# Two attention layers on eight cores: the last part issued tile by tile, with an order of its own for each engine

**Profile.** One profiled execution on the slowest core, in us unless ns is written; L12 is line 12 of the kernel. 1 busy time (PEld: TensorE's weight loads), 2 busy tenths in 40 slices (PEclk: granted clock), 3 DMA queues, 4 the chain that ended last, 5 costly groups with the idle time before them and its releaser, 6 DMA issues.

```text
span 184.5 us, 3476 instructions; the slowest of 8 cores (183.1 to 184.5 us)
## 1 busy us (share of the span) xinstructions
PE 172.1 (93%) x1161; PEld 102.8 (56%) x1165; DVE 113.9 (62%) x247; ACT 102.3 (55%) x196; POOL 37.6 (20%) x70
## 2 busy tenths in 40 slices
PE   7999899999997999999899999998989989799992
PEld 2567566646525556355554444454438656386992
DVE  5436668756673596887968889600625397454840
ACT  3054228776886656244668878799930268241710
POOL 7100010222054020000000000194902820014000
PEclk9999999999999999999999999999999999999999
DMA  5576930000000004473433944200000000000001
GB/s 117 151 159 174 242 119 4 4 7 4 5 11 12 0 2 145 113 147 110 113 60 73 280 169 147 82 5 0 4 0 0 0 0 4 0 0 0 4 7 52
DMA packets 7912, 11.64 MB, mean 63 GB/s; under 512 B 504, under 2 KB 5048, under 8 KB 7896
## 3 DMA queue, kind: packets, MB, share of 16 engines
q1 hardware_dynamic: 7896, 11.43, 23.5%
HBM read 9.36 MB, written 1.84 MB: 61 GB/s over the span
## 4 chain that ended last, share of the span: by engine, by line
PE 70%; DVE 19%; ACT 5%; issue 4%; DMA 1%; DVEq 0%; ACTq 0%
PE PS L766 11%; PE PS L562 10%; DVE na_half L973 8%; PE PS L777 8%; PE PS L567 5%; PE PS L728 5%; PE PS L646 4%; PE PS L685 4%; PE PS L716 3%; PE PS L696 3%; PE PS L627 3%; PE PS L634 3%; PE PS L669 3%; DVE parts L926 3%; PE PS L572 2%
## 5 line engine op out<-in xcount | busy, mean ns | idle before, releaser
L973 DVE TENSOR_REDUCE na_half<-PS 128x2 f32<-128x1024 f32 x32 | 38.7, 1223 | 5.4 <-PE PS L685 5.1
L898 ACT ACTIVATE prob<-PS 128x512 f32<-128x512 f32 x64 | 34.3, 596 | 6.7 <-PE PS L728 6.4
L766 PE MATMUL PS<-prob,Vst 128*32 128x256 f32 (+2 forms) x352 | 30.9, 429 | 1.6 <-DVE prob L951 0.9
L646 PE MATMUL PS<-parts,selects 128*128 128x512 f32 (+2 forms) x80 | 20.2, 380 | 0.6 <-DVE parts L926 0.6
L1120 POOL CAST mp<-na 128x16 fp32r<-128x16 f32 (+1 forms) x12 | 2.3, 194 | 86.5 <-issue 41.3
L818 ACT ACTIVATE parts<-PS,first 128x512 fp32r<-128x512 f32 (+2 forms) x12 | 7.1, 591 | 21.5 <-PE PS L562 21.5
L896 ACT ACTIVATE prob<-PS 77x512 f32<-77x512 f32 x32 | 17.5, 588 | 2.3 <-PE PS L716 1.8
L777 PE MATMUL PS<-quiet 128*128 128x512 bf16 x53 | 15.8, 433 | 1.5 <-DVE quiet L1011 1.2
L728 PE MATMUL PS<-Qh,QK 64*128 64x256 f32 x128 | 16.1, 328 | 0.6 <-issue 0.5
L728 PEld LDWEIGHTS PS<-Qh,QK 64*128 64x128 f32 x128 | 9.8, 185 | 12.2 <-ACT prob L898 7.9
L926 DVE SCALAR_TENSOR_TENSOR parts<-PS,first,parts 128x512 fp32r<-128x512 f32 (+2 forms) x12 | 7.6, 629 | 14.3 <-ACT parts L818 14.3
(11 more groups left out here) (99 smaller groups left out, 265.9 us busy)
## 6 DMA issues: line engine op xcount, KB each, us to landing
k_rows<-parts SPq DMA_DIRECT2D x6, 256.0 KB
QK<-k_rows SPq DMA_DIRECT2D x4, 384.0 KB, 5.8
late<-in_late SPq DMA_DIRECT2D x5, 256.0 KB, 4.2
xT<-in_xT SPq DMA_DIRECT2D x2, 512.0 KB, 6.0
X<-in_x SPq DMA_DIRECT2D x2, 512.0 KB, 6.2
xT<-in_w SPq DMA_DIRECT2D x2, 512.0 KB, 7.6
normedT<-in_w SPq DMA_DIRECT2D x1, 1024.0 KB, 6.8
w_sa<-in_saw SPq DMA_DIRECT2D x1, 768.0 KB, 9.0
```

Of the source, the lines that this page charges most:

```text
L646: ins = mm(ps[:, j * count:(j + 1) * count], sel(first_pair + j, which), parts[:, n % CHUNKS, part, 0:count], start=(part == 0), stop=(par ...
L766: ins = mm(out, weight, moving, start=(kt == 0), stop=(k != 1 or kt == KT - 1))
L898: ins = act_fn(prob1[:, u % PROBS1, n:QUAD:2, :], ps.rearrange("p (h t) -> p h t", h=2), ACT.Exp, scale=SCALE)
L973: return vec.tensor_reduce(na_half[:, g % 2, tb, :, n, tile], ps.rearrange("p (s k) -> p s k", s=2), AX.X, ALU.max, negate=True)
```

**Old kernel.**

| quantity | value |
|---|---|
| time, median of 3 runs | 186.5 us (186.4 to 186.62) |
| the profiled execution's own time | 186.28 us |
| its span, slowest core (all cores 183.1 to 184.5) | 184.5 us |
| PE busy | 172.1 us, 93% |
| DVE busy | 113.9 us, 62% |
| ACT busy | 102.3 us, 55% |
| granted TensorE clock, mean of each core | 0.997 to 1.000 |
| filler matmuls (L777) | 53, 15.8 us |
| chain that ended last, by engine | PE 70%, DVE 19%, ACT 5%, issue 4% |

**Reference program.**

```python
def _L1_xattn_ref(queries, context, ...):          # queries: output of a first cross attention
    qn = layernorm(queries, ln1_g, ln1_b)
    q, k, v = jnp.split(qn @ sa_in_w.T + sa_in_b, 3, axis=-1)
    sa = merge_heads(attention(split_heads(q), split_heads(k), split_heads(v)))
    x = queries + (sa @ sa_out_w.T + sa_out_b)
    xn = layernorm(x, ln2_g, ln2_b)
    cq = split_heads(xn @ cq_w.T + cq_b)
    ck = split_heads(context @ ck_w.T + ck_b)
    cv = split_heads(context @ cv_w.T + cv_b)
    ca = merge_heads(attention(cq, ck, cv))
    x = x + (ca @ co_w.T + co_b)
    xn = layernorm(x, ln3_g, ln3_b)
    h = jax.nn.gelu(xn @ w1.T + b1, approximate=False)
    return x + (h @ w2.T + b2)
```

**Modification.** The last part leaves `make_plan` and gets four lists, one for each engine, with items by tile. The chunk-0 transposes of `ta1` and their product `o1a` come ahead of the last quad's; the residual X enters the projection's sum as a product with the identity (`res`); statistics (`bn`, `mv`) and `norm` read that sum in PSUM, and ScalarE copies it to X (`xcopy`). GpSimd adds the next bias after that copy. `s2` makes two quads at once from 64 rows each, and its maximum, subtraction and exponential run over 616 columns; `pv2` runs by tile and by halves of the quads. `bvec` items stand where filler stood, and filler drops from 41 matmuls in the last part to 13. The diff, cut:

```diff
     more = {**{5 + n: [("fetch", "late", n)] for n in range(5)},
             11: [("fetch", "w1", 0)], 12: [("fetch", "w1", 1)], 13: [("fetch", "w2")], 20: [("v2",)], 21: [("split1", 0)], 22: [("split1", 1), ("k2", 0)],
-            23: [("k2", 1)], 28: [("mask", 0), ("split2", 0)], 29: [("mask", 1), ("split2", 1)]}
+            23: [("k2", 1)], 27: [("ta1", 0, 0)], 28: [("mask", 0), ("split2", 0), ("ta1", 0, 1)], 29: [("mask", 1), ("split2", 1)]}
...
-    plan += [("pv1", UNITS1 - 1), ("warm", "out1", 3), ("out1", NQUAD - 1), ("warm", "ta1", 3)]
-    plan += [("ta1", c) for c in range(KC)] + [("warm", "o1", 3)]
-    for n, name in ((1, "o1"), (2, "o2")):
-        for i in range(OT):
-            plan += [(name, i), ("stats", n, i, i + 1), ("rstd", n, i, i + 1)]
-        plan += [("norm", n, 0, OT)] + ([("gelu",)] if n == 2 else [("split2", 2), ("split2", 3)])
-        plan += [("bvec", f) for f in range(FC // 2 * (n - 1), FC // 2 * n)]
-        plan += [("warm", f"t{n + 1}", 8)] + [(f"t{n + 1}", c) for c in range(KC)] + [("warm", f"t{n + 1}b", 4)]
-        if n == 1:
-
-            steps = [(g, i) for g in range(NQUAD) for i in range(OT)]
-            plan += [("q2", 0), ("q2", 1)]
-            for m in range(len(steps) + LAG2):
-                plan += [("s2", *steps[m])] if m < len(steps) else []
-                plan += [("tp2", *steps[m - LAG2])] if m >= LAG2 else []
-                plan += [("pv2", 0)] if m == LAG2 + len(steps) // 2 + 1 else []
-            plan += [("pv2", 1), ("out2", 0), ("warm", "out2", 2), ("out2", 1)]
-            plan += [("warm", "ta2", 3)] + [("ta2", c) for c in range(KC)] + [("warm", "o2", 3)]
-    plan += [("up", f) for f in range(FC)] + [("down", i) for i in range(OT)]
     return plan
 
 
-PLAN = make_plan()
+BODY = make_plan()
+
+
+def by_tile(kind, *rest):
+    return [(kind, *rest, c) for c in range(KC)]
+
+
+def tensor_tail():
+
+    plan = [("pv1", UNITS1 - 1), ("res", 1, 0), ("warm", "out1", 1), ("out1", NQUAD - 1), ("o1a", 0), ("res", 1, 1)]
+    plan += [("ta1", 1, 0), ("ta1", 1, 1), ("o1a", 1), ("o1", 0), ("o1", 1)] + [("bvec", f) for f in range(4)]
+    plan += [("warm", "t2", 1)] + by_tile("t2", 0) + [("bvec", 4)] + by_tile("t2", 1) + by_tile("q2", 0)
+    plan += [("q2", 1, 0), ("s2", 0, 0), ("q2", 1, 1), ("s2", 0, 1), ("warm", "s2", 3)]
+    plan += [("s2", 1, 0)] + by_tile("tp2", 0, 0) + [("s2", 1, 1)] + by_tile("tp2", 0, 1) + [("pv2", 0, 0)] + by_tile("tp2", 1, 0)
+    plan += [("pv2", 0, 1)] + by_tile("tp2", 1, 1) + [("out2", 0), ("pv2", 1, 0), ("pv2", 1, 1), ("res", 2, 0)]
+    plan += by_tile("ta2", 0) + [("out2", 1), ("warm", "o2", 1), ("o2", 0), ("res", 2, 1)] + by_tile("ta2", 1)
+    plan += [("warm", "o2b", 2), ("o2", 1)] + [("bvec", f) for f in range(5, FC)]
+    plan += by_tile("t3", 0) + [("warm", "t3", 2)] + by_tile("t3", 1) + [("warm", "up", 3)]
+    return plan + [("up", f) for f in range(FC)] + [("down", i) for i in range(OT)]
+
+
+def scalar_tail():
+
+    plan = [("pv1", UNITS1 - 1), ("ta1", 1, 0), ("xcopy", 1, 0), ("xcopy", 1, 1), ("t2", 0, 0), ("t2", 1, 0)]
+    plan += [("q2", 0, 0), ("q2", 1, 0), ("q2", 1, 1), ("exp2", 0, 0), ("exp2", 0, 1)] + by_tile("tp2", 0, 0)
+    plan += [("exp2", 1, 0)] + by_tile("tp2", 0, 1) + [("exp2", 1, 1)] + by_tile("tp2", 1, 0) + [("tp2", 1, 1, 0)]
+    plan += [("pv2", 1, 1), ("ta2", 0, 0), ("ta2", 1, 0), ("gelu",), ("xcopy", 2, 0), ("xcopy", 2, 1)]
+    return plan + by_tile("t3", 0) + by_tile("t3", 1) + [("up", f) for f in range(FC)]
+
+
+def vector_tail():
+
+    def norms(n):
+        return [("bn", n, 0), ("mv", n, 0), ("bn", n, 1), ("mv", n, 1), ("norm", n, 0, 1), ("norm", n, 1, 2)]
+
+    plan = [("out1", NQUAD - 1), ("ta1", 1, 1)] + norms(1) + [("t2", 0, 1), ("bvec", 4), ("t2", 1, 1), ("q2", 0, 1)]
+    plan += [("s2", 0, 0), ("s2", 0, 1), ("s2", 1, 0), ("s2", 1, 1), ("pv2", 0, 1), ("tp2", 1, 1, 1), ("out2", 0), ("ta2", 0, 1)]
+    plan += [("out2", 1), ("ta2", 1, 1)] + norms(2) + by_tile("t3", 0) + [("bvec", FC - 1)] + by_tile("t3", 1)
+    return plan + [("up", f) for f in range(FC)] + [("down", i) for i in range(OT)]
+
+
+def pool_tail():
+
+    plan = [("rstd", 1, 0, 1), ("rstd", 1, 1, 2), ("bias", 1, 0), ("bias", 1, 1), ("split2", 2), ("split2", 3)]
+    return plan + [("rstd", 2, 0, 1), ("rstd", 2, 1, 2), ("bias", 2, 0), ("bias", 2, 1)]
+
+
+PLAN = BODY + tensor_tail()
+ACT_PLAN, DVE_PLAN, POOL_PLAN = BODY + scalar_tail(), BODY + vector_tail(), BODY + pool_tail()
...
                 if kind in ("t2", "t3"):
-                    pe.wait_ge(*NORMED[int(kind[1]) - 1, OT - 1])
-                    return transposed(ps, A, range(OT), out)
-                if kind in ("ta1", "ta2"):
-                    pe.wait_ge(*READ["out" + kind[-1], (NQUAD if kind == "ta1" else HALVES2) - 1])
...
-                if kind in ("o1", "o2"):
+                if kind == "o1":
+                    pe.wait_ge(*READ["ta1", 1, i])
+                    return mm(ps[:, 0:DIM], ownT[:, 0, 1, out], w_so[:, 1, :], start=False, stop=True)
+                if kind == "o2":
                     for c in range(KC):
-                        pe.wait_ge(*READ["ta" + kind[-1], c])
-                    return by_token(ps[:, 0:DIM], ownT[:, 0], out, w_so if kind == "o1" else w_co, slice(0, DIM))
+                        pe.wait_ge(*READ["ta2", i, c])
+                        ins = mm(ps[:, 0:DIM], ownT[:, 0, c, out], w_co[:, c, :], start=False, stop=(c == KC - 1))
+                    return ins
...
-                    g, n = w[1], w[1] * QUAD // NHEAD
-                    pe.wait_ge(*READ["q2", n])
-                    pe.wait_ge(masked2, n + 1)
-                    return mm(ps[:, 0:QUAD * CTX], Q2[:, n, out],
-                              K2h[:, g * QUAD:(g + 1) * QUAD, :].rearrange("p h k -> p (h k)"), start=True, stop=True)
+                    tile = slice(w[1] * P, (w[1] + 1) * P)
+                    pe.wait_ge(*READ["q2", w[1], i])
+                    pe.wait_ge(masked2, i + 1)
+                    for q in range(HALVES2):
+                        g = HALVES2 * i + q
+                        r = slice(q * HALF, (q + 1) * HALF)
+                        ins = mm(ps[:, q * BLK:q * BLK + QUAD * CTX], Q2[r, i, tile],
+                                 K2h[r, g * QUAD:(g + 1) * QUAD, :].rearrange("p h k -> p (h k)"), start=True, stop=True)
+                    return ins
                 if kind == "tp2":
 
-                    step = w[1] * OT + i
-                    pe.wait_ge(exp2_ready, step + 1)
+                    unit_no = w[1] * HALVES2 + w[2]
+                    pe.wait_ge(exp2_ready, unit_no + 1)
                     for h in range(QUAD):
-                        ins = nc.tensor.transpose(ps[0:CTX, h * P:(h + 1) * P], below2[:, step, h * CTX:(h + 1) * CTX], ident)
+                        ins = nc.tensor.transpose(ps[0:CTX, h * P:(h + 1) * P],
+                                                  below2[:, HALVES2 * unit_no + i, h * CTX:(h + 1) * CTX], ident)
...
+                elif w[0] == "res":
+
+                    n, t = w[1:]
+                    for free in BEFORE[w]:
+                        pe.wait_ge(*free)
+                    pe.wait_ge(bias_added, (n - 1) * OT + t + 1)
+                    mm(PS[:, sum_bank(n, t), 0:DIM], ident, X[:, t, :], start=True, stop=False)
+                elif w[0] == "o1a":
+
+                    t = w[1]
+                    pe.wait_ge(*READ["ta1", 0, t])
+                    mm(PS[:, sum_bank(1, t), 0:DIM], ownT[:, 0, 0, t * P:(t + 1) * P], w_so[:, 0, :], start=False, stop=False)
...
+                elif kind == "xcopy":
+
+                    n, t = w[1:]
+                    act.wait_ge(stat_ready, STAT_NO[n, t])
+                    act_fn(X[:, t, :], PS[:, sum_bank(n, t), 0:DIM], ACT.Copy).then_inc(x_copied, 1)
+                elif kind == "exp2":
+                    unit_no = w[1] * HALVES2 + i
+                    act.wait_ge(*READ["s2", w[1], i])
+                    below = below2[:, HALVES2 * unit_no:HALVES2 * (unit_no + 1), :]
+                    act_fn(below, below, ACT.Exp, scale=SCALE).then_inc(exp2_ready, 1)
...
+                    unit_no = w[1] * HALVES2 + i
+                    heads = ps.rearrange("p (q x) -> p q x", q=HALVES2)[:, :, 0:QUAD * CTX].rearrange("p q (h k) -> p q h k", h=QUAD)
+                    top = top2[:, unit_no].rearrange("p (q h) -> p q h", q=HALVES2)
+                    below = below2[:, HALVES2 * unit_no:HALVES2 * (unit_no + 1), :].rearrange("p q (h k) -> p q h k", h=QUAD)
                     dve.wait_ge(*SIDE[w])
-                    vec.tensor_reduce(top2[:, step, :], heads, AX.X, ALU.max).then_inc(top2_ready, 1)
-                    dve.wait_ge(top2_ready, step + 1)
-                    return vec.tensor_tensor(below2[:, step, :].rearrange("p (h k) -> p h k", h=QUAD), heads,
-                                             top2[:, step, :].unsqueeze(2).to_broadcast([P, QUAD, CTX]), ALU.subtract)
```

(125 more changed lines are left out.)

124 lines of the change are left out of this document (67 added, 57 removed).

**After the run.** Run time went down by 3.1%.

The changed kernel took 181.02 us (median of 180.13, 181.02 and 181.41) against 186.56 us before: ratio 0.9692, 95% interval 0.9671 to 0.9714. The medians are 5.5 us apart; the ratio, taken over the executions together, stands for 5.7 us. A fourth execution, disturbed on one die, is left out of both figures. The profiled execution took 181.41 us.

The account below looks back on a forecast made before the run. A chain of waits between engines was taken to bound the kernel after self-attention, TensorE pacing only the feed-forward stages. Savings 4.0 + 1.6 + 3.6 = 9.2, less 1.4, gave 186.5 - 7.8 = 178.7 us, range 176.3 to 181.8.

Parts of the forecast that it names:

- First stretch: From the start of the output projection to VectorE's first row maximum, 9.2 us before; forecast to save 4.0 us.
- Cross scores: Cross-attention score stage, said to be paced by VectorE: 8 operations on 616 columns replace 16 on 308, saving 1.6 us.
- VectorE paces them, so its saving is the stage's: In the cross scores, VectorE sets the pace, so cutting its 8.0 us to 6.4 shortens the stage by 1.6.
- Third stretch: From the last subtraction of the cross scores to the first up product, 14.2 us before; forecast to save 3.6 us.
- give-back: 1.4 us returned: GELU table load ahead of copies the second normalisation awaits, and longer exponentials alternating with transpose copies.
- The transposes moved into the self-attention cost about nothing: Transposes moved into the self-attention were claimed to add about no time.
- The clock: Strongest way to end slower, held unlikely: half clock in the feed-forward stages adds 11.7 us, giving 190.4; slower overall 0.06.

**Why the prediction was right in direction and 2 us too low.**

Forecast: 186.5 - 7.8 = 178.7 us, range 176.3 to 181.8. Measured: 181.0 us, ratio 0.9692. The main cause of the gain is a shorter chain of hand-overs after the self-attention: from ScalarE's last copy of its sums to the first product of the feed-forward layer (up) 34.37 us became 27.28 on a core at full clock. Most of these 7.1 us is carried by three parts: tile by tile, residuals out of VectorE's chain, and, least, the wider score operations. With all three undone (and the bias products widened to 100 columns) it was 33.4 us, up to 1.1 of it clock; singly they were worth 2.10, 1.83 and 0.39 us. The kernel's time gained less than the chain, because TensorE's clock fell on the cores that ended last.

The three savings forecast for the chain, 4.0 + 1.6 + 3.6 us less 1.4 given back, were 3.35 + 1.76 + 1.98 us with nothing given back. The sums, 7.8 and 7.1, are close because errors of opposite sign met; that part is luck.

- **First stretch, 4.0 us predicted.** Measured from the last copy to VectorE's first row maximum of the cross scores: 12.17 to 8.82, 3.35 us at full clock, and 1.9 us on the slowest core, which had lost clock. Put back alone, tile order takes 1.16 us of it away and the residual 1.35 (with all three undone 2.6 of the 3.35 are gone, on a core at full clock).
- **Cross scores, 1.6 us predicted from 0.8 us for an operation on 616 columns.** The operation took 0.80 us as estimated and VectorE's stretch shrank from 8.01 to 6.25 us, a little more than forecast. But the step "VectorE paces them, so its saving is the stage's" failed: with only these operations put back to 308 columns the kernel took 179.97 us against 179.83. VectorE was 1.0 us longer, but the sums of the second attention were copied only 0.39 us later: with the wide operations TensorE has other work queued ahead of the last transposes and begins them 0.60 us after the exponential that they read, with the narrow ones 0.14 us. From the first maximum to that copy 11.80 us became 10.48; the wide operations carry 0.39 of these 1.3 us.
- **Third stretch, 3.6 us predicted, less a give-back.** From the last subtraction of the scores to the up products 14.19 us became 12.21, 2.0 us. The term was set too high by 1.6: it had to carry the 0.6 us that TensorE's queue took back from the wide operations, and filler, which the forecast counted, was hardly in the way: before, the filler ahead of the up products ended at 169.62, 0.2 us after ScalarE's last copy, and the first up product is recorded from 169.56. The rest of the 1.6 has no run of its own. Behind the last copy of the second attention's sums 10.40 us became 7.98.
- **The give-back of 1.4 us was put in the wrong place.** The GELU table load (157.68 to 158.96 on core 4) and the copies behind it cost nothing: VectorE was busy with the second tile's statistics until 159.65 and began to normalise right there. The longer exponentials that alternate with copies cost nothing either: the last one started 0.09 us after the last subtraction. The 1.4 us only stood in for savings that were set too high.
- **"The transposes moved into the self-attention cost about nothing" was wrong.** They cost 0.26 us each: the stretch of 7.89 us became 8.41, and with them behind the last values it was 7.90 again, while from there to the query products 6.48 us passed either way.
- **The clock.** The prediction named it as the strongest way to end slower and held it unlikely, because the idle gaps stay near 1 us. That step failed: on four of eight cores the clock fell to 0.50 at about 142 us, though TensorE's rows show no idle time there, and the last part took 28.75 us instead of 27.28. Just ahead TensorE had run sixteen products of one column each, with 1 filler matmul behind them where there had been 8. With the bias products alone widened from 1 to 100 columns, no core of four executions fell and the kernel took 179.83 us, by the ratios 1.0 us less. The changed kernel's own executions say the same: 180.13 us where no core fell, 181.02 and 181.41 where six and four did. The fall hit the 12 query products, not the feed-forward stages, so it cost 1.5 us on a core and not 11.7.

So on the slowest cores of the two profiled executions: -7.1 (chain) + 0.5 (self-attention) + 1.5 (clock) + 0.5 (a later start of that core) - 0.5 (end of the kernel, cause open) = -5.1 us, as their spans differ (184.5 to 179.4). Over the executions together it is 5.5 us by the medians and 5.7 by the ratio. The range held with 0.8 us to spare, since the missed terms are small beside it.

What stays open: the 1.0 to 2.1 us of the last part that remain with all three parts undone. They lie among the paired score matmuls, the values by tile and the half projection made ahead, which were not run apart.

**What to carry to other kernels.**

When TensorE waits on a chain of small steps, look for what each hand-over really needs: one tile instead of two (worth 2.1 us here), and no addition that a matmul can take into its sum (1.8 us). Before a faster engine is counted as a gain, read in the trace when the work it feeds could start anyway; here 0.6 of 1.0 us was lost in another engine's queue. When filler is replaced by useful work, full busy time proves nothing: look at the granted clock of every core, in more than one execution.

**What the runs showed of the hardware that was not expected.**

A TensorE that is busy on paper can lose its clock. Sixteen instructions of one column in 1.84 us were followed by 0.50 on four of eight cores; with 100 columns in 1.92 us, and all else the same, none fell in four executions. The same program lost it on four cores in one execution, on six in another and on none in a third (180.13 us, all cores 0.999 or 1.000). How many columns it takes was not measured, and wide products alone don't hold it: with the three parts undone too TensorE stood still in this gap (0.85 of 2 us busy on core 4), and three of eight cores fell there with 100 columns. The Trainium skill, "TensorE: Matmul & The Clock Gate", section "What's actually happening", says that the hardware's look at TensorE's activity isn't tied to the start of a kernel; the differing cores and executions fit that.

A normalisation of one tile on VectorE took 0.92 us from SBUF beside an addition on GpSimd, 0.41 us from SBUF without one, and 0.54 us from PSUM, also beside one.

A gap that costs nothing by itself can be dear for the work behind it. With tile order, residual and wide score operations all undone the chain was still 1 us shorter than before on a core whose clock fell once, but the kernel was 1.5 us slower (187.77 against 186.31 us), with a mean clock of 0.972 to 0.989 in the profiled execution.
